# Dividing the gate passes of an mLSTM cell over two score groups, and moving the gates' tanh behind the copies of k

### Which function is being tuned?

```
q, k, v, o = xn @ Wq.T, xn @ Wk.T, xn @ Wv.T, xn @ Wog.T     # 8 heads, 32 wide for q and k, 64 for v
i, f = 15 * tanh((xn @ Wi.T + bi) / 15), 15 * tanh((xn @ Wf.T + bf) / 15)
# for each token:
m_new = maximum(f + m, i)
C = exp(f + m - m_new) * C + exp(i - m_new) * outer(k, v)
n = exp(f + m - m_new) * n + exp(i - m_new) * k
h = (q * s) @ C / (maximum(abs((q * s) @ n), exp(-m_new)) + 1e-6)
y = (sigmoid(o) * (layernorm(h) * ln_w + ln_b)) @ Wout.T
```

### Which lines change?

Before, gate passes 0 to 3 stood alone, and passes 4 to 7 alternated with the four scores of the first group. After, passes 0 to 3 alternate with the scores of the first group, and passes 4 to 7 with those of the second group, which stands behind `k_proj` in the next step. The gates are therefore complete only there; so ScalarE's copy of their low part and its two tanh move from the end of the step to behind `k_evac`, and VectorE's `gate_add` from before `exponents` to behind `k_low`, directly ahead of `gate_chain`. No instruction is added or left out in a step.

```diff
                 e_d_evac(n)
                 new_evac(n)
-                gate_low(n + 1)
-                gate_tanh(n + 1)
                 for i in OUT_PARTS[0:2]:
                     staging.high(act, i)
...
                 decay_weights(n, 0, 1)
                 if ahead:
                     k_evac(n + 1)
+                    gate_low(n + 1)
+                    gate_tanh(n + 1)
                 for g in range(G):
                     decay_weights(n, 1, g)
...
                 hot_evac(n, 1)
-                if ln_ahead:
-                    gate_low(n + 2)
-                    gate_tanh(n + 2)
...
                 q_decayed(n)
-                gate_add(n + 1)
                 exponents(n, 0)
...
                 if ahead:
                     k_low(n + 1)
+                    gate_add(n + 1)
                     gate_chain(n + 1)
                 attend(n, 1, 0)
...
                     q_decayed(n + 1)
-                    if ln_ahead:
-                        gate_add(n + 2)
                     exponents(n + 1, 0)
...
             def gates_and_first_scores(after, n):
 
                 gates_ready(after)
-                for i in range(GATE_PASSES):
-                    gate_pass(after, i)
-                    if i == GATE_PASSES - HG - 1:
-                        pe.wait_ge(S["og_tanh_done"], n.count(2, 2))
-                        scores_ready(n, 0, 0)
-                    if GATE_PASSES - HG <= i + 1 < GATE_PASSES:
-                        score(n, 0, 0, i + 1 - (GATE_PASSES - HG))
+                gate_pass(after, 0)
+                pe.wait_ge(S["og_tanh_done"], n.count(2, 2))
+                scores_ready(n, 0, 0)
+                for j in range(HG):
+                    score(n, 0, 0, j)
+                    if j + 1 < HG:
+                        gate_pass(after, j + 1)
+
+            def gates_and_second_scores(after, n):
+
+                scores_ready(n, 0, 1)
+                for j in range(HG):
+                    score(n, 0, 1, j)
+                    gate_pass(after, HG + j)
...
                     k_proj(f)
-                scores(n, 0, 1)
+                if ahead:
+                    gates_and_second_scores(f, n)
+                else:
+                    scores(n, 0, 1)
                 if ahead:
                     pe.wait_ge(S["q_done"], f.count(1, 1))
                     v_proj(f, 0)
```

### Where does the old version spend its time?

The page is one execution under the profiler, slowest core; times in us unless marked ns, Lnnn a source line. Parts: engine busy times, 40 slices in busy tenths (PEclk is TensorE's granted clock), DMA queues, the critical chain, the costliest instruction groups (busy, mean ns, idle before and its releaser), DMA issues. The chain is left out here.

```text
span 2080.8 us, 37073 instructions
## 1 busy us (share of the span) xinstructions
PE 2025.7 (97%) x11968; PEld 1726.6 (83%) x11968; DVE 1634.8 (79%) x3193; ACT 1237.7 (59%) x2444; POOL 597.8 (29%) x657
## 2 busy tenths in 40 slices
PE   6999999998899999999999999999987999999999
PEld 5888888887889888888988888888876888888887
DVE  6777777775788888888888888888876777777775
ACT  5877787785544444454444445444434777777776
POOL 3221222121333434243342324334243122122211
PEclk9999999999999999999999999999997999999999
DMA  4211211124564655656555564555643121122101
GB/s 161 96 61 60 81 81 62 59 86 141 166 175 150 169 177 155 183 161 172 153 165 182 156 182 156 172 161 157 187 133 107 61 82 62 60 81 81 61 39 61
DMA packets 102591, 254.61 MB, mean 122 GB/s; under 512 B 10416, under 2 KB 19136, under 8 KB 90640
## 3 DMA queue, kind: packets, MB, share of 16 engines
q1 hardware_dynamic: 97040, 244.16, 37.3%
q10 hardware_dynamic: 5328, 9.52, 1.5%
q0 software_dynamic: 176, 0.34, 0.0%
HBM read 169.83 MB, written 84.15 MB: 122 GB/s over the span
## 5 line engine op out<-in xcount | busy, mean ns | idle before, releaser
L413 DVE TENSOR_TENSOR ffn_h_lo<-ffn_hb,ffn_h_hi 128x512 fp32r<-128x512 f32 x512 | 353.1, 690 | 149.7 <-ACT ffn_h_hi L333 143.7
L329 ACT ACTIVATE ffn_hb<-ffn_hb,w_b 128x512 f32<-128x512 f32 x512 | 338.8, 662 | 84.5 <-PE ffn_hb L449 69.2
L333 ACT ACTIVATE ffn_h_hi<-ffn_hb 128x512 fp32r<-128x512 f32 x512 | 307.1, 600 | 16.2
L852 ACT ACTIVATE cell_wt<-cell_wt,cell_cols 128x128 f32<-128x128 f32 x512 | 159.5, 392 | 30.2 <-DVE cell_wt L1025 30.2
L757 POOL TENSOR_TENSOR cell_state_bd<-cell_state,w_head_mask 128x260 f32<-128x260 f32 x128 | 77.9, 630 | 299.9 <-DVE cell_state L1064 266.3
L1208 PE MATMUL cell_wb<-vo_hi,cell_xt_hi 128*128 128x512 f32 x384 | 158.7, 413 | 0.8 <-ACT cell_og L832 0.7
L292 POOL TENSOR_TENSOR ffn_xb<-x_first,w_b_half 128x512 f32<-128x512 f32 x64 | 86.1, 1375 | 234.9 <-DVE out_buffer L380 224.8
L292 POOL TENSOR_TENSOR ffn_xb<-ffn_x_odd,w_b_half 128x512 f32<-128x512 f32 x64 | 87.3, 1395 | 225.0 <-DVE out_buffer L380 225.0
L1210 PE MATMUL cell_wb<-vo_lo,cell_xt_hi 128*128 128x512 f32 x384 | 151.4, 394 | 0.0
L1209 PE MATMUL cell_wb<-vo_hi,cell_xt_lo 128*128 128x512 f32 x384 | 150.4, 392 | 0.0
L1326 PEld LDWEIGHTS cell_n_b<-cell_v,cell_a 128*128 128x128 f32 x1024 | 137.9, 196 | 11.2 <-DVE cell_a L1032 3.2
(11 more groups left out here) (195 smaller groups left out, 5855.3 us busy)
## 6 DMA issues: line engine op xcount, KB each, us to landing
cell_d_wide<-cell_d_scratch SPq DMA_DIRECT2D x32, 1024.0 KB, 5.3
cell_k_stack<-cell_k_scratch SPq DMA_DIRECT2D x96, 256.0 KB, 6.0
cell_q_stack<-cell_q_scratch SPq DMA_DIRECT2D x96, 256.0 KB, 8.1
x_after_ffn<-out_buffer SPq DMA_DIRECT2D x16, 1024.0 KB, 3.8
x_first<-x_after_ffn SPq DMA_DIRECT2D x32, 512.0 KB, 9.2
out_buffer<-x_after_ffn SPq DMA_DIRECT2D x32, 512.0 KB, 4.1
cell_q_scratch<-cell_q_parts SPq DMA_DIRECT2D x32, 512.0 KB, 2.8
cell_k_scratch<-cell_k_parts SPq DMA_DIRECT2D x32, 512.0 KB, 2.8
```

What stands on the lines that cost most here:

```text
L329: nc.scalar.activation(bank[:, :], bank[:, :], ACT.Gelu_apprx_tanh, bias=b1[:, j:j + 1]).then_inc(gelu_done, 1)
L333: nc.scalar.activation(h_hi[:, j % RING], bank[:, :], ACT.Copy).then_inc(h_hi_done, 1)
L413: nc.vector.tensor_tensor(h_lo[:, j % RING], h_bank[j % RING][:, :], as_f32(h_hi[:, j % RING]), ALU.subtract)\
L852: last = nc.scalar.activation(wt[:, g, j, c], wt[:, g, j, c], ACT.Exp, bias=cols[:, n.parity, c, r:r + 1])
```

### What were the times without the change?

| | before |
|---|---|
| time, median of 3 runs | 2084.14 us (2082.12 to 2084.31) |
| profiled execution | 2082.63 us, span 2080.8 us |
| TensorE (PE) busy | 2025.7 us, 97% |
| VectorE (DVE) busy | 1634.8 us, 79% |
| ScalarE (ACT) busy | 1237.7 us, 59% |
| GpSimd (POOL) busy | 597.8 us, 29% |
| granted TensorE clock | 0.99 of full speed |
| one step of the cell (the stretch 1019.00 to 1052.00 us) | 33.00 us, PE busy 33.00, DVE 28.70, ACT 15.22 |
| VectorE's sum of the gate parts (L957) | mean 408 ns |

### What did the forecast say?

TensorE was taken as the bound, busy for all 33.00 us of a step. Over 31 steps, 0.35 us of waiting less 0.13 of gain gave about +7 us, stated as 2090 us, range 2080 to 2101.

### Faster or slower?

The kernel now needs 1.3% more time.

The changed kernel took 2110.72 us (median of 4, 2109.01 to 2111.18) against 2084.22 us (median of 4) for the kernel before: a ratio of 1.0127, with a 95% interval of 1.0112 to 1.0142. It is slower by 26.5 us. I had forecast 2090 us, with 2101 as the upper bound: the direction was right, the size was not.

A forecast was written before the change was run, and what follows sets the result against it.

The forecast's parts named there:

- the direction: Whole kernel: slower by over 0.2%, chance 0.57; within 0.2%, 0.28; faster by over 0.2%, 0.15.
- VectorE's delay: VectorE's gate chain and all behind it move by about 1.9 us, while TensorE moves by 0.40.
- The forecast wait: TensorE waits for normalised x: 1.5 us relative delay exceeds slack of 1.03 or about 1.3, costing about 0.35 a step.
- The gain: TensorE's gate passes and scores: 1.80 us becomes 1.70, saving 0.10 a step, perhaps 0.15; 3 to 5 over 31 steps.
- The way that would have brought it to 2080 us: Strongest opposing case: chain delay just under the slack, TensorE never waits, saved pace shows in full; faster by over 0.2%: 0.15.

### Why was the prediction right in its direction and wrong in its size?

The prediction was 2090 us (2080 to 2101), slower by 6; measured were 2110.7 us, slower by 26.5.

**The main cause.** The tanh of the gates went from a place where nothing waited for it (done 7 us ahead of its reader) into the middle of a hand-over from ScalarE to VectorE and back, with TensorE's next work queued behind it on both. ScalarE had to wait 1.14 us for VectorE's sum and VectorE 1.19 us for ScalarE's tanh, in every step, while other work stood behind. With the alternation of gate passes and scores undone and only the tanh moved, the kernel took 2112.7 us; with the alternation kept and both waits filled with other work (half of the decay weights on ScalarE, the normalisation of x on VectorE), 2086.3 us, against 2084.7 us for the kernel before and 2110.7 us for the change. Of the 26.3 us between the two profiled executions, 9.6 lie in the 29 middle steps as the wait for the copy of v less the small gain (0.33 us a step), 9.0 in the extra length of every second of them (0.5 to 0.7 us), which went when the normalisation of x was moved ahead of the gate chain, and 7.7 ahead of, in and behind the first and last steps.

**VectorE's delay was right.** The prediction had the gate chain move by 1.9 us (0.25 for the later score, 0.5 for the sum, 1.04 for the tanh and the rest hand-over). The trace shows 1.90 us. It had VectorE stand in front of the tanh "with nothing else to do", which was so only by the order of the program: with the normalisation of x put there, VectorE started it 0.19 us after the sum.

**The step that failed: the queue of ScalarE was left out.** The prediction followed what stood behind the tanh on VectorE, and never asked what stood behind it on ScalarE: eight pieces of decay weights (2.45 us) and the copy of v, on which TensorE's turning of k waits. ScalarE had 5.67 us idle after that copy, and in the kernel before TensorE turned k 2.2 us after v was done (1034.38 to 1036.55); the moved work and its wait are 0.38 + 1.14 + 1.04 = 2.56 us, more than that slack. They cost TensorE 0.35 us in each step, 1.4 us in the first and 3.6 us in the last of the overlapped steps. With the normalisation of x moved ahead of the gate chain, so that in the middle steps only this wait was left, the kernel was still 15.0 us slower than before (2099.6 against 2084.7 us). The idle time was there, but on the wrong side of the instruction that mattered. That the wait for v is 0.35 us a step, just the figure that was forecast for the wait for x, is chance. The Trainium skill, "TensorE: Matmul & The Clock Gate", section "Architectural detail: the array is 16× 32×32, not 1× 128×128", states that the queues of ScalarE and VectorE are strict FIFO; the trace agrees, with decay weights that stood ready and 1.14 us of idle time ahead of the tanh in front of them.

**The forecast wait was real, but mis-sized, because waits of two engines overlap.** The prediction gave TensorE 0.35 us of waiting for the normalised x in each step. After the change it was 0.13 us in every second step and nothing in the others, since TensorE had already stood for v and came later to x. With the wait for v taken away alone (four of the eight decay weights made ahead of the tanh), the turning of x came 0.91 us behind the scores instead of 0.48, 0.43 us of waiting in the worst step and 0.28 in the other, which is the forecast size, and the kernel still took 2105.5 us, with no time won in the 29 middle steps (976.1 against 975.8 us). VectorE's lateness ran on to the low part of the turned x, 13 us further on, and cost another 0.13 us ahead of the first gate pass and 0.10 behind it in the slow steps; that was not forecast. With the normalisation of x moved into VectorE's own wait alone, these went, all steps took 33.34 us, and 11.1 us came back (2110.7 to 2099.6).

**The gain was forecast at 0.10 to 0.15 us a step and is 0.05.** The prediction priced eight pairs of score and gate pass at 0.213 us each, 1.70 in all; they took 0.90 + 0.85 = 1.75, since the first gate pass behind the turning of the output takes 0.20 us in either order. The four lone gate passes of the kernel before had held this slow one in their 0.56 us, and it was taken for a cost that the pairs would save. The product that follows a score also starts slower, 1.43 us for the first q products instead of 1.37. The prediction counted this as a gain (up to 0.05) where scores no longer stand last, ahead of v, and not as a loss where they now do, ahead of q. A step without waits took 32.96 us instead of 33.01.

**The ends of the loop were not looked at.** The forecast multiplied one step by 31. In the step in which VectorE waits 4.96 us for the first x of the next layer, the sum of the gates stands behind that wait and v behind the sum, so that TensorE waited 3.6 us there; before, the tanh was long done. With both waits of the ordinary step filled, TensorE still waited 1.4 us for v there, and that step was still 2.7 us longer than before (40.42 against 37.70), which is more than the 1.5 us that 0.05 us in 30 steps would give.

**The way that would have brought it to 2080 us,** the delay just under the slack and TensorE never waiting, failed on both counts: TensorE waited, and the pace was worth 0.05 us a step, 1.5 us in all and not 4.

**What stays open.** In ten of the fourteen slow steps the q and k products also ran 0.14 to 0.18 us slower than in the others (4.24 against 4.10 us for 36 passes), at a granted clock of 1.00. This is about 2 us in all. What slows them is not known. The 1.9 us ahead of the first step were not split up either; TensorE had the lower granted clock of 1.2 GHz for 6.8 us there after the change and for 3.4 before (between 480 and 505 us of the span), and how much of the 1.9 us this is stays open.

### What carries over to other kernels?

Before a small instruction with a hand-over is moved to where it is needed, list what stands behind it in the queue of each engine that takes part, and for each the first reader and its slack: the cost is the hand-over's wait plus its work, and it falls on the reader with the least slack and not on the engine's idle total. Where it must stand there, put ready work of the right length inside the wait on both sides; one side alone brought back 5 or 11 us of 26, both together 24. And weigh the first and last steps on their own, since an engine that waits for a transfer there passes the wait on to everything that was moved behind it.

### What did the runs show of the hardware?

In a row of their own, scores (96x128) start 112 ns apart and passes of 256 columns 114 ns; a pair of both takes 213 ns, 13 ns less than the two apart, at a granted clock of 1.00. Four more such pairs in a step are the 0.05 us that were saved. A 256-column or 512-column product behind the last score takes some 55 ns longer to its next start, once. The Trainium skill, "TensorE: Matmul & The Clock Gate", section "Back-to-back issue gap", gives about 81 ns for matmuls of 128 columns in a stream of weight loads and matmuls; the 112 ns measured here decide. It also says that weight load and matmul together set the spacing; no run here separates the two.

VectorE's own instructions became longer though nothing in them changed: over the 29 middle steps the two broadcast additions of the decay weights (groups of the DVE, after, then before: busy, mean ns, idle) took 0.3 us more each, and the whole engine 22.7 us more.

```profile
L1022 DVE TENSOR_TENSOR cell_wt<-cell_d_wide,w_mask 128x1024 f32<-128x1024 f32 x58 | 110.3, 1902 | 0.0
```

```profile
L1025 DVE TENSOR_TENSOR cell_wt<-cell_d_wide,w_mask 128x1024 f32<-128x1024 f32 x58 | 92.8, 1600 | 0.0
```

The first of the two stands beside GpSimd's products for the output gate in the timeline (2.31 us, where it took 1.98 before), and the sum of the gates, which had stood among them, is gone from there. That GpSimd's work is what stretches them was not tested, and in the kernel with both waits filled the two still took 1860 ns each without TensorE waiting for them in the middle steps.
